# First layer of the edge network on four 32-row tiles, issued between the second layers of the first two quarters

## The edit

The first layer is cut into four matmuls of 256 columns, each on its own 32-row tile of the array (16 rows of it used). Two of them write the halves of `pair` that take columns 0 to 255 of a bank, two write into the two banks of `w_ps[1]`. SiLU reads the two places in two operations. The tensor engine issues the first layer after the first quarter's second layer and ahead of the last quarter's `sum_up` of the group before, and it waits for SiLU ahead of the second quarter's second layer, which overwrites `w_ps[1]`. The scalar engine takes SiLU ahead of the copy of `y_ps` and of the square root; the vector engine's norm goes behind the second quarter's products. The features and the first layer's weights are loaded into four places in place of two.

```diff
-        e8_s = [sb(f"e8_s{v}", [48, WIN]) for v in range(2)]
+        e8_s = [sb(f"e8_s{v}", [96 + 2 * NB, CW]) for v in range(2)]
...
         def load_e8(sp, g, v):
-            for h in range(2):
-                sp.dma_start(e8_s[v][32 * h:32 * h + 2 * NB, :], e8[bass.ds(g, 1), h, :, :].rearrange("g f e -> (g f) e")).then_inc(e8_in[v], 16)
+            for k in range(4):
+                half, h = k // 2, k % 2
+                sp.dma_start(e8_s[v][32 * k:32 * k + 2 * NB, :], e8[bass.ds(g, 1), h, :, half * CW:(half + 1) * CW].rearrange("g f e -> (g f) e")).then_inc(e8_in[v], 16)
...
+            def hidden_ps(half):
+
+                return w_ps[1][:, :, 0, :] if half else pair[:, :, 0:CW]
...
                         def silu(g, v):
                             act.wait_ge(hid_mm, g + 1)
                             since(act, w_mm, 4 * g - 4)
-                            act.activation(hid[v][:, :, :], pair[:, :, :], ACT.Silu, scale=HID_SCALE).then_inc(silu_done, 1)
+                            for half in range(2):
+                                last = act.activation(hid[v][:, :, half * CW:(half + 1) * CW], hidden_ps(half), ACT.Silu, scale=HID_SCALE)
+                            last.then_inc(silu_done, 1)
...
+                            if more:
+                                silu(g + 1, (s + 1) % 2)
                             if not isinstance(g, int) or g > 0:
                                 take_part(g - 1, (s - 1) % 8, b if r > 0 else b - 1, (r - 1) % 4)
                             if r == 2 and exists(b - 1):
                                 deviation(b - 1)
-                            if more:
-                                silu(g + 1, (s + 1) % 2)
...
                         def first_layer(g, v, k):
-                            pe.wait_ge(e8_in[v], 32 * k + 32)
-                            for h in range(2):
-                                at = slice(32 * h, 32 * h + 2 * NB)
-                                last = pe.matmul(pair[:, h, :], fc0_s[at, :], e8_s[v][at, :], start=True, stop=True)
+                            pe.wait_ge(e8_in[v], 64 * k + 64)
+                            since(pe, mid_done, 4 * g - 4)
+                            for n in range(4):
+                                at = slice(32 * n, 32 * n + 2 * NB)
+                                last = pe.matmul(hidden_ps(n // 2)[:, n % 2, :], fc0_s[at, :], e8_s[v][at, :], start=True, stop=True)
                             last.then_inc(hid_mm, 1)
...
                             second_layer(g, v, 0)
-                            if not isinstance(g, int) or g > 0:
-                                sum_up(g - 1, 1 - v, QS - 1)
                             if more:
...
                                 first_layer(g + 1, 1 - v, 4 * i + (s + 1) // 2)
+                            if not isinstance(g, int) or g > 0:
+                                sum_up(g - 1, 1 - v, QS - 1)
                             if exists(b - 2):
                                 down(b - 2, 2 * r + 1)
 
-                            second_layer(g, v, 1)
                             if more:
                                 pe.wait_ge(silu_done, g + 2)
                             elif r == 1:
                                 pe.wait_ge(bias_added, b - 1)
+                            second_layer(g, v, 1)
...
                             messages(g, v, k, 0)
-                            if r == 2 and exists(cA):
-                                norm(cA, kA)
                             select(g, v, half, r, i, 1)
                             messages(g, v, k, 1)
                             if exists(b - 2):
                                 take(b - 2, half, 2 * r + 1)
+                            if r == 2 and exists(cA):
+                                norm(cA, kA)
```

More of the change, by code:

```diff
@@ L119, in gnn_moe @@
         b2_s = sb("b2_s", [NE, D])
-        fc0_s = sb("fc0_s", [48, P])
+        fc0_s = sb("fc0_s", [96 + 2 * NB, P])
         fc1_s = sb("fc1_s", [P, D])
@@ L223, in _ @@
                         if p == 4:
-                            for h in range(2):
-                                sp.dma_start(fc0_s[32 * h:32 * h + 2 * NB, :], fc0).then_inc(wl_in, 16)
+                            for k in range(4):
+                                sp.dma_start(fc0_s[32 * k:32 * k + 2 * NB, :], fc0).then_inc(wl_in, 16)
                             for h in range(2):
@@ L297, in _ @@
                     h_of(PAIRS - 1)
-                    act.wait_ge(wl_in, 16 * 11)
+                    act.wait_ge(wl_in, 16 * 13)
                     act.mul(wsc_s[:, :, :], wsc_s[:, :, :], float(INV_M * C_S))
```

## What the kernel has to compute

```python
hid = silu(edge_length_embedded @ fc_w0 / sqrt(8))       # first layer, 8 -> 64
w = hid @ fc_w1 / sqrt(64)                               # second layer, 64 -> 256
midA = wA * xs0 * sh0                                    # wA..wD: quarters of w; xs: gathered rows
midD = wD * einsum('euc,ec->eu', xs1, sh1) * INV_SQRT3
midB = (wB * xs0)[:, :, None] * sh1[:, None, :]
midC = wC[:, :, None] * xs1 * sh0[:, None, :]
y = segment_sum(..., edge_dst)                           # sums by target node
# then linear layers, residual, layernorm, and per node:
for e in range(8):
    h = gelu(tokens @ w1[e] + b1[e]); y = h @ w2[e] + b2[e]
    out = out + combine[:, e:e + 1] * y
```

## Baseline

| | |
|---|---|
| time, median of 3 (lowest, highest) | 2152.76 us (2149.69, 2153.24) |
| profiled execution: time, span | 2150.95 us, 2149.2 us |
| tensor engine busy (matmul) | 2025.3 us, 94% |
| vector engine busy | 1716.5 us, 80% |
| scalar engine, GpSimd busy | 741.1 us, 1525.0 us |
| 500 to 2000 us: tensor engine, vector engine busy | 1466.60 us, 1239.31 us |
| chain that ended last: tensor engine, vector engine | 70%, 13% |
| a third group of four (`r` = 2): transposes of the norm (line 493) start | 1024.58 us |

### One profiled run, no edit

How to read it: one execution, slowest core, us unless ns; L and a number is a source line. 1 busy time by engine, 2 the same in 40 slices (tenths; PEclk the granted TensorE clock), 3 DMA queues, 4 the chain that set the end, 5 groups by cost and what they waited for, 6 DMA issues and landing times.

```text
span 2149.2 us, 57497 instructions
## 1 busy us (share of the span) xinstructions
PE 2025.3 (94%) x22533; PEld 1509.1 (70%) x22533; DVE 1716.5 (80%) x3638; ACT 741.1 (34%) x1078; POOL 1525.0 (71%) x1588
## 2 busy tenths in 40 slices
PE   6577999999999999999999999999999999999998
PEld 5345677777777777677777677677677677677686
DVE  8567887887887977977977977977978978878863
ACT  5111333333333333333332342432433433333332
POOL 1677777777777777777777777777777777777710
PEclk9768999999999999999999999999999999999999
DMA  8745443443444443434434434434434434434410
GB/s 268 247 129 169 124 126 111 130 124 111 129 121 115 128 120 114 130 116 119 127 113 123 126 110 128 124 113 128 125 110 128 125 111 129 125 111 128 120 43 9
DMA packets 124406, 267.92 MB, mean 125 GB/s; under 512 B 35719, under 2 KB 61743, under 8 KB 123919
## 3 DMA queue, kind: packets, MB, share of 16 engines
q0 software_dynamic: 76768, 211.52, 34.0%
q1 hardware_dynamic: 43664, 46.06, 7.0%
q10 hardware_dynamic: 3712, 6.71, 0.9%
HBM read 244.77 MB, written 19.40 MB: 123 GB/s over the span
## 4 chain that ended last, share of the span: by engine, by line
PE 70%; DVE 13%; issue 5%; POOL 5%; ACT 3%; DVEq 0%; POOLq 0%; ACTq 0%; DMA 0%
PE w_ps L940 14%; PE e_ps L560 13%; PE y_ps L653 9%; PE y_ps L651 8%; PE pair L474 6%; POOL xs L771 5%; PE pair L517 4%; PE pair L930 3%; PE pair L518 3%; PE pair L519 3%; DVE mid L644 3%; DVE mid L645 3%; PE pair L486 2%; ACT L798 1%; PE pair L482 1%
## 5 line engine op out<-in xcount | busy, mean ns | idle before, releaser
L771 POOL DMA_INDIRECT xs<-h_table,src_s x1564 | 1515.1, 969 | 527.0 <-issue 520.3
L643 DVE TENSOR_TENSOR mid<-w_ps,xs 128x512 f32<-128x512 f32 x392 | 269.5, 687 | 282.1 <-PE w_ps L940 248.7
L940 PE MATMUL w_ps<-fc_s,hid 64*128 64x256 f32 x3136 | 456.5, 411 | 1.1 <-ACT hid L798 1.1
L560 PE MATMUL e_ps<-w_s,g_s 128*128 128x256 f32 x1568 | 391.0, 392 | 1.4 <-DVE X L634 0.8
L644 DVE TENSOR_TENSOR mid<-w_ps,xs 128x768 f32<-128x768 f32 x392 | 371.0, 947 | 0.0
L645 DVE TENSOR_TENSOR mid<-w_ps,xs 128x768 f32<-128x768 f32 x392 | 371.0, 946 | 0.0
L560 PEld LDWEIGHTS e_ps<-w_s,g_s 128*128 128x128 f32 x1568 | 283.2, 191 | 116.4 <-issue 84.9
L940 PEld LDWEIGHTS w_ps<-fc_s,hid 64*128 64x128 f32 x3136 | 276.5, 190 | 120.5 <-issue 81.0
L653 PE MATMUL y_ps<-mid,sel 128*32 128x128 f32 x9408 | 334.0, 276 | 0.0
L653 PEld LDWEIGHTS y_ps<-mid,sel 128*32 128x32 f32 x9408 | 277.1, 112 | 69.8 <-issue 3.6
L651 PE MATMUL y_ps<-mid,sel 128*32 128x256 f32 x3136 | 254.0, 396 | 72.3 <-DVE mid L645 60.6
(11 more groups left out here) (121 smaller groups left out, 1702.2 us busy)
## 6 DMA issues: line engine op xcount, KB each, us to landing
xs<-h_table,src_s POOLq DMA_INDIRECT x1564
xnT<-xnT_d SPq DMA_DIRECT2D x25, 256.0 KB
e_s<-in_e SPq DMA_DIRECT2D x196, 32.0 KB
h_table<-hrow SPq DMA_DIRECT2D x24, 256.0 KB, 3.0
xnT_d<-X_all ACTq DMA_DIRECT2D x4, 1536.0 KB, 14.7
X<-in_x SPq DMA_DIRECT2D x24, 256.0 KB, 3.1
out<-X SPq DMA_DIRECT2D x24, 256.0 KB
X_all<-in_x POOLq DMA_DIRECT2D x6, 896.0 KB, 12.1
```

Of the source, the lines that this page charges most:

```text
L560: last = pe.matmul(e_ps[:, t, :], g_s[e % 2][:, m, t * P:(t + 1) * P], w2_s[:, e, m, :], start=(m == 0), stop=(m == 1))
L643: dve.tensor_tensor(mk[:, :, 0:8:7, :], wk[:, :, 0:2, :], x_rows[:, :, None, 0:MUL].to_broadcast((P, n, 2, MUL)), ALU.mult)
L771: pool.indirect_dma_start(xs[v][:, q, pos, :], None, h_table, bass.IndirectOffsetOnAxis(ap=src_s[half][:, r * GT + q * SUBS + pos:r * GT + ...
L940: last = pe.matmul(w_ps[q % 2][:, par, h, :], hid[v][at, h, q * P:(q + 1) * P], fc1_s[at, :], start=True, stop=True)
```

## Forecast, written ahead of the run

The prediction took the tensor engine to bound the kernel in the steady part. Its sum was 0.49 us in some 90 groups, 44 us less, giving 2109 us, range 2094 to 2133.

## Timing with the edit

About level: a run takes 0.18% less time than it did.

The changed kernel takes 2147.91 us (median of 13 runs, 2144.12 to 2151.59) against 2151.53 us of the kernel before (13 runs, 2149.38 to 2155.49): ratio 0.9982, 95% interval 0.9974 to 0.9991. It is faster by 3.6 us (0.2%), where 44 were forecast. The profiled execution spans 2146.9 us against 2149.2; in it the tensor engine is busy for 1996.2 us in place of 2025.3, so most of the work it was spared did not shorten the kernel.

The account below looks back on a forecast made before the run.

Parts of the forecast that it names:

- the tensor engine bounds the kernel in the steady part: From 500 to 2000 us: tensor engine busy 1466.6 of 1500 us, vector engine 1239.3; work issued per edge group counts in full.
- the first layer falls by 0.49 us: First layer, each group: four row tiles overlap like the segment sum's column tiles, 1.13 us becomes 0.64.
- SiLU fits behind the last segment sum and the down projection: SiLU's two halves, about 1.2 us, fit behind 1.2 and 1.9 us of tensor work, half a microsecond to spare.
- the later norm gives back the 0.6 us: Every fourth group: the 0.60 us pause goes, but the norm's result comes some 4 us later and gives 0.6 back.
- strongest way to the other side: First layer's weight loads don't overlap, it keeps 1.1 us; later norm, earlier SiLU wait cost 0.3 a group: 2180 us; slower 0.07.

## Review

### Why the prediction was wrong

The main cause: the kernel had a second limit at most 0.5% behind the tensor engine, the gathers of node rows that GpSimd issues, and the gain ran into it. 1,564 gathers, each 0.969 us on average with 0.30 us of issue ahead of it, stand back to back from 62.8 to 2054.1 us in the kernel before. With a quarter of them left out of both kernels, the changed one took 2093.60 us against 2127.06: the same change was then worth 33.5 us. With all gathers it was worth 3.6.

Group by group, from the start of the first products of a group to that of a later one, in the profiled executions:

| stretch, us | before | after | before, 3 of 4 gathers | after, 3 of 4 gathers |
|---|---|---|---|---|
| up to group 0 | 74.1 | 81.6 | 74.1 | 82.2 |
| groups 0 to 15 | 327.1 | 322.8 | 304.1 | 299.1 |
| groups 16 to 95, each | 20.43 | 20.32 | 20.41 | 19.95 |
| from group 96 on | 113.9 | 116.6 | 113.7 | 115.2 |

The points of the prediction, one by one:

- Forecast: the tensor engine bounds the kernel in the steady part, so what it issues per group counts in full. The first half holds from group 16 on: with fewer gathers the kernel before still took 20.41 us a group. The second half is the step that failed. It weighed the tensor engine against the vector engine alone and had no term for GpSimd, which the page lists at 71% against the tensor engine's 94%. That looks like room, but the page of the profile doesn't count issuing as busy: in one row stand 1515.1 us of gathers and 527.0 us of idle time, nearly all of it issue; without the 50.8 us ahead of the first gather that makes 1991.3 us, all of the time from the first gather to the last. Here is that row of the page before, and after it the one of the page after:

```profile
L771 POOL DMA_INDIRECT xs<-h_table,src_s x1564 | 1515.1, 969 | 527.0 <-issue 520.3
```

```profile
L776 POOL DMA_INDIRECT xs<-h_table,src_s x1564 | 1511.1, 966 | 533.5 <-issue 519.2
```

  Sixteen gathers took 20.37 us in the kernel before and 20.33 after, where fewer of them took over 1 us (176 against 187): that is the floor, 0.06 to 0.10 us below the 20.43 us a group of the kernel before. So the 80 groups from 16 to 95 gave back 0.10 us each (8.2 us), in place of the 0.46 that the tensor engine had gained (80 x 0.46 = 36.8).
- What hid the limit: in the kernel before, neither the tensor engine nor GpSimd had to wait for the other from group 16 on. The products there began some 5 us after the last gather of their quarter in the first 12 groups and 11 us in the last 12 (medians): the tensor engine slowly fell behind. After the change it is 3.9 to 4.5 us from the 13th group on, with a least of 1.8: it runs right behind the landing rows.
- Forecast: the first layer falls by 0.49 us, if four row tiles overlap as four column tiles do. They overlap, but not quite as well: from first start to last end, the forecast's measure, 1.13 us became 0.71 and not the 0.64 of the segment sum's column tiles. From its start to the next instruction's start, 1.06 became 0.65. By either measure the term was about 0.41. The Trainium skill, "TensorEngine Tiling (Array Packing)", section "Theoretical Speedup", gives up to four times where the small dimension is at most 32 and up to two where it is at most 64. From two tiles at a time to four the traces show 1.06 / 0.65 = 1.6 times.
- Forecast: SiLU fits behind the last segment sum and the down projection. It does: its two halves take 0.598 and 0.590 us, and from 300 to 2000 us no wait of the tensor engine for SiLU is listed.
- Forecast: the later norm gives back the 0.6 us won where the square root no longer stands ahead of SiLU. In part: the pause ahead of the transposes is 0.45 us in the group shown, and 7.1 us over 20 groups from 300 to 2000 us, where the pause for SiLU had cost 12.1.
- Not in the sum at all: the start. The features and weights come in 12 small transfers in place of 6, which share a queue with the stores of the gather table. The first gather starts at 69.4 us in place of 62.8. With those loads moved to the idle start of the queue it starts at 62.15, and the kernel takes 2142.73 us in place of 2147.91: 5.2 us of the missing gain.

So in the profiled executions the start cost 7.5 us, the first 16 groups gave 4.4, the next 80 gave 8.2 and the end cost 2.8: 2.3 us less in all. With a quarter of the gathers left out of both kernels the start cost 8.1, the first 16 groups gave 5.0, the next 80 gave 36.8 and the end cost 1.4. The price at the end wasn't tried by itself, and its cause stays open.

The forecast's strongest way to the other side (weight loads that don't overlap) did not happen; the limit it missed was one that it had no term for.

### What to carry to other kernels

Before a gain on the busiest engine is counted in full, work out each other engine's own shortest time a round, its issue gaps included: an engine at 71% busy whose every gap is the same 0.30 us of issue has no slack. A producer that runs ahead and never waits for a free buffer is at its limit, even while the engine behind it sets the pace. Extra small transfers in setup are best put where their queue is idle, not ahead of the stores that the first gather needs.

### What the runs showed of the hardware that was not expected

- An indirect gather of 128 rows of 1 KB costs GpSimd 0.946 us at the median and, back to back, 0.30 us between two, in all five kernels measured; 187 of 1,564 took over 1.0 us in the kernel before (1.445 at most), so the mean distance was 1.27 us.
- GpSimd, at 71% busy third behind the tensor engine (94%) and the vector engine (80%), set the pace after the change. The Trainium skill, "Perfetto Trace Analysis", section "Identifying the Most-Contended Engine", says of the occupancy of VectorE, ScalarE and GpSimd that "for these engines it is also a fair measure of how close you are to roofline". The measurement differs: at a busy share of 71% GpSimd had nothing left, since its issue gaps aren't counted as busy.
- In the first 16 groups GpSimd set the pace even before the change: a quarter fewer gathers took 23 us off them.
